# The prologue written as one order for each engine, and w2's low part on GpSimd

## The edit

The slots up to 3 are no longer made by the pipeline's slot function on TensorE, ScalarE, VectorE and GpSimd; each of them has a function `prologue` with an order of its own for the same calls, and SyncE keeps its slots. In them TensorE begins with 16 transposes of the identity that nothing reads, project_v of unit 0 writes the bank `mix`, w1's low part is made in two pieces with other work between, and w2 is split in two halves whose low parts GpSimd subtracts. The semaphore d_bcol becomes three. The loop and the end are as before. The diff, cut to its core (the later half of each prologue goes on in the same manner):

```diff
--- the shared pipeline
         def pipeline(eng, slot):
-            for s in range(-3, FIRST):
-                slot(UNIT * s, s % 2, lambda k: 0 <= s + k < NP, s)
+
             with eng.Fori(UNIT * FIRST, UNIT * LAST + 1, 2 * UNIT) as base:
-                slot(base, 0, lambda k: True, None)
-                slot(base + UNIT, 1, lambda k: True, None)
+                slot(base, 0, lambda k: True)
+                slot(base + UNIT, 1, lambda k: True)
             for s in range(LAST + 2, NP + 3):
-                slot(UNIT * s, s % 2, lambda k: 0 <= s + k < NP, s)
+                slot(UNIT * s, s % 2, lambda k: s + k < NP)
--- sync: as before, s from -2
+            for s in range(-2, FIRST):
+                slot(UNIT * s, s % 2, lambda k: s + k >= 0)
             pipeline(sp, slot)
--- gpsimd
+            def weight_low_plain(n, nth, k0, k1):
+                pool.wait_ge(a_whi, nth)
+                pool.tensor_tensor(lo[n][:, k0:k1, :], raw[n][:, k0:k1, :], hi[n][:, k0:k1, :].bitcast(F32),
+                                   ALU.subtract).then_inc(p_wlo, 1)
...
+            def prologue():
+                rstd1(0)
+                rstd1(1 * UNIT)
+                rstd1(2 * UNIT)
+                pool.wait_ge(d_bo, 1)
+                add_bo(0, 0)
+                scale_prob(0, 0)
+                scale_prob(0, 1)
+                rstd1(3 * UNIT)
+                weight_low_plain("w2", 7, 0, FC // 2)
+                add_bo(1 * UNIT, 1)
+                scale_prob(1 * UNIT, 0)
+                scale_prob(1 * UNIT, 1)
+                rstd2(0)
+                rstd1(4 * UNIT)
+                weight_low_plain("w2", 8, FC // 2, FC)
...
+                scale_prob(3 * UNIT, 1)
+                add_b2(2 * UNIT, 0)
+
+            prologue()
             pipeline(pool, slot)
--- tensor
-            def project_v(g):
+            def project_v(g, bank):
                 for j in range(GG):
                     for k in range(DC):
-                        mm = split_product_rows(att[:, 0, j * D:(j + 1) * D], nxT_hi[:, k, j * P:(j + 1) * P],
+                        mm = split_product_rows(bank[:, j * D:(j + 1) * D], nxT_hi[:, k, j * P:(j + 1) * P],
                                                 nxT_lo[:, k, j * P:(j + 1) * P], "wv", k, k == 0, k == DC - 1)
                 mm.then_inc(s_v, UNIT)
...
+            def prologue():
+                pe.wait_ge(p_ident, 1)
+                for _ in range(16):
+                    nc.tensor.transpose(att[:, 0, 0:P], ident[:, :], ident[:, :])
+                pe.wait_ge(dma_cols, 16)
+                pe.wait_ge(dma_w["wq"], 16)
+                bias_behind(mlp[:, 0:DC], "wq", 1, 0, DC).then_inc(s_bcol, 1)
+                pe.wait_ge(dma_w["wk"], 16)
+                bias_behind(mix[:, 0:DC], "wk", 1, 0, DC).then_inc(s_bcol, 1)
+                nx_transpose(0)
+                pe.wait_ge(dma_w["wv"], 16)
+                pe.wait_ge(d_bq, 2)
+                bias_behind(mlp[:, 0:DC], "wv", 1, 0, DC).then_inc(s_bcol, 1)
+                pe.wait_ge(d_nxT, 8)
+                project_qk(0, "wk", 1)
+                project_qk(0, "wq", 0)
+                pe.wait_ge(dma_w["wo"], 16)
+                pe.wait_ge(d_bv, 1)
+                bias_out()
+                scores(0)
+                pe.wait_ge(d_wlo, 3)
+                project_v(0, mix)
+                nx_transpose(1 * UNIT)
+                pe.wait_ge(dma_w["w1"], 16)
+                pe.wait_ge(d_bo, 1)
+                bias_quarter(2)
+                bias_quarter(3)
+                pe.wait_ge(d_nxT, 16)
+                project_qk(1 * UNIT, "wk", 1)
+                project_v(1 * UNIT, att[:, 0, :])
+                project_qk(1 * UNIT, "wq", 0)
+                pe.wait_ge(d_v, 16)
+                prob_transpose(0, 0, 0)
+                prob_transpose(0, 0, 1)
+                pe.wait_ge(a_qk, 12)
+                nx_transpose(2 * UNIT)
+                prob_transpose(0, 1, 0)
+                prob_transpose(0, 1, 1)
+                pe.wait_ge(d_probT, 8)
+                scores(1 * UNIT)
+                weigh_values(0, 0)
+                pe.wait_ge(d_nxT, 24)
+                project_qk(2 * UNIT, "wk", 1)
+                bias_quarter(1)
+                project_out(0)
+                pe.wait_ge(d_score, 16)
+                project_v(2 * UNIT, att[:, 0, :])
+                project_qk(2 * UNIT, "wq", 0)
+                pe.wait_ge(d_v, 24)
+                prob_transpose(1 * UNIT, 0, 0)
+                pe.wait_ge(a_qk, 20)
+                nx_transpose(3 * UNIT)
+                prob_transpose(1 * UNIT, 0, 1)
+                prob_transpose(1 * UNIT, 1, 0)
+                prob_transpose(1 * UNIT, 1, 1)
+                bias_quarter(0)
+                pe.wait_ge(d_nxT, 32)
+                project_qk(3 * UNIT, "wk", 1)
+                pe.wait_ge(a_qk, 24)
+                n2_transpose(0)
+                scores(2 * UNIT)
+                weigh_values(1 * UNIT, 1)
+                pe.wait_ge(d_n2T, 8)
...
+            prologue()
             pipeline(pe, slot)
--- scalar
+            def prologue():
+                act.wait_ge(dma_cols, 16)
+                weight_high("wq", 0, 0, DC)
+                weight_high("wk", 0, 0, DC)
+                nxT_high(0)
+                weight_high("wv", 0, 0, DC)
+                weight_high_plain("wo", 0, DC)
+                k_out(0)
+                q_out(0)
+                softmax(0, 0)
+                nxT_high(1 * UNIT)
+                softmax(0, 1)
+                softmax(0, 2)
+                softmax(0, 3)
+                k_out(1 * UNIT)
+                q_out(1 * UNIT)
+                nxT_high(2 * UNIT)
+                weight_high("w1", 2, 0, 1)
+                weight_high("w1", 2, 1, 2)
+                weight_high_plain("w2", 0, FC // 2)
+                oT_high(0)
+                softmax(1 * UNIT, 0)
+                softmax(1 * UNIT, 1)
+                softmax(1 * UNIT, 2)
+                softmax(1 * UNIT, 3)
+                k_out(2 * UNIT)
+                nxT_high(3 * UNIT)
+                q_out(2 * UNIT)
+                n2T_high(0)
+                weight_high_plain("w2", FC // 2, FC)
+                act.wait_ge(s_score, 24)
+                k_out(3 * UNIT)
+                oT_high(1 * UNIT)
+                softmax(2 * UNIT, 0)
...
+            prologue()
             pipeline(act, slot)
--- vector, slot of before
...
-                if s == 0:
-                    weight_low_plain("wo", 4, 0, DC)
-                if s == 1:
-                    weight_low("w1", 5, 2)
-                    weight_low_plain("w2", 6, 0, FC)
                 if has(-1):
                     ln2_apply(before)
...
--- vector
+            def prologue():
+                dve.wait_ge(dma_cols, 16)
+                ln1_stats(0, 0)
+                weight_low("wq", 1, 0, 0, DC)
+                ln1_apply(0, 0)
+                bias_column(0, mlp[:, 0:DC], d_bq)
+                scale_bq()
+                bias_column(1, mix[:, 0:DC], d_bk)
+                weight_low("wk", 2, 0, 0, DC)
+                nxT_low(0)
+                ln1_stats(1 * UNIT, 1)
+                edges(0)
+                bias_column(2, mlp[:, 0:DC], d_bv)
+                ln1_apply(1 * UNIT, 1)
+                weight_low("wv", 3, 0, 0, DC)
+                ln1_stats(2 * UNIT, 0)
+                dve.wait_ge(dma_rows, 16)
+                row_bo()
+                score_max(0, 0)
+                score_max(0, 1)
+                score_max(0, 2)
+                score_max(0, 3)
+                nxT_low(1 * UNIT)
+                edges(1 * UNIT)
+                ln1_apply(2 * UNIT, 0)
+                sums_inverse(0, 0)
+                v_out(0, 0, mix)
+                v_out(1 * UNIT, 1, att[:, 0, :])
+                sums_inverse(0, 1)
+                ln1_stats(3 * UNIT, 1)
+                probT_out(0, 0, 0)
+                probT_out(0, 0, 1)
+                probT_out(0, 1, 0)
+                probT_out(0, 1, 1)
+                ln1_apply(3 * UNIT, 1)
+                weight_low_plain("wo", 4, 0, DC)
+                nxT_low(2 * UNIT)
+                score_max(1 * UNIT, 0)
+                score_max(1 * UNIT, 1)
+                oT_low(0)
+                score_max(1 * UNIT, 2)
+                score_max(1 * UNIT, 3)
+                weight_low("w1", 5, 2, 0, 1)
+                sums_inverse(1 * UNIT, 0)
+                residual(0, 0)
+                v_out(2 * UNIT, 0, att[:, 0, :])
+                ln2_stats(0)
+                sums_inverse(1 * UNIT, 1)
+                ln1_stats(4 * UNIT, 0)
+                probT_out(1 * UNIT, 0, 0)
+                probT_out(1 * UNIT, 0, 1)
+                probT_out(1 * UNIT, 1, 0)
+                nxT_low(3 * UNIT)
+                probT_out(1 * UNIT, 1, 1)
+                ln2_apply(0)
+                weight_low("w1", 6, 2, 1, 2)
+                edges(2 * UNIT)
+                n2T_low(0)
+                score_max(2 * UNIT, 0)
```

(199 more changed lines are left out.)

40 lines of the change are left out of this document (7 added, 33 removed).

## The program it belongs to

```python
nx = _ln(x, ln1_g, ln1_b)
q = (nx @ wq + bq).reshape(b, s, H, HD).transpose(0, 2, 1, 3)    # k, v likewise; H = 8, HD = 32
bias = jnp.where(adj_matrix > 0, 0.1 * edge_attr_matrix * adjf, -jnp.inf)[:, None]   # edge_attr is adj
scores = jnp.einsum('bhqd,bhkd->bhqk', q, k) / np.sqrt(HD) + bias
attn = jax.nn.softmax(scores, axis=-1)
out = jnp.einsum('bhqk,bhkd->bhqd', attn, v)
out = out.transpose(0, 2, 1, 3).reshape(b, s, d)
x1 = residual + (out @ wo + bo)
n2 = _ln(x1, ln2_g, ln2_b)
mlp = jax.nn.gelu(n2 @ w1 + b1, approximate=False) @ w2 + b2      # w1: 256 x 1024, w2: 1024 x 256
return x1 + mlp
```

## The kernel as it stood

| | |
|---|---|
| time, median of 3 runs | 743.91 us |
| the profiled execution's own time | 742.87 us |
| its span | 741.1 us |
| TensorE matmuls busy | 720.8 us (97%) |
| VectorE busy | 605.6 us (82%) |
| ScalarE busy | 487.4 us (66%) |
| GpSimd busy | 281.6 us (38%) |
| the chain of work that ended last | TensorE 92%, VectorE 3%, DMA 1%, ScalarE 1% |

### Its profile

The page is one execution under the profiler, slowest core; times in us unless marked ns, Lnnn a source line. Parts: engine busy times, 40 slices in busy tenths (PEclk is TensorE's granted clock), DMA queues, the critical chain, the costliest instruction groups (busy, mean ns, idle before and its releaser), DMA issues.

```text
span 741.1 us, 22059 instructions
## 1 busy us (share of the span) xinstructions
PE 720.8 (97%) x7484; PEld 703.5 (95%) x7484; DVE 605.6 (82%) x2160; ACT 487.4 (66%) x1574; POOL 281.6 (38%) x328
## 2 busy tenths in 40 slices
PE   6879999999999999999999999999999999999998
PEld 6768999999999999999999999999999999999998
DVE  4898879878788887879888788987879888877874
ACT  3656777656676765777766577765667676667731
POOL 1364422344432344432334442334443234443420
PEclk9999999999999999999999999999999999999999
DMA  8011111111110011111101111011111001111000
GB/s 284 24 37 37 52 48 27 29 49 50 50 50 21 28 50 50 50 50 28 42 28 50 50 50 36 30 34 50 50 50 50 21 28 51 37 37 30 16 16 30
DMA packets 37539, 33.23 MB, mean 45 GB/s; under 512 B 2304, under 2 KB 37120, under 8 KB 37504
## 3 DMA queue, kind: packets, MB, share of 16 engines
q1 hardware_dynamic: 36416, 31.74, 14.2%
q10 hardware_dynamic: 1088, 1.05, 0.4%
HBM read 24.39 MB, written 8.39 MB: 44 GB/s over the span
## 4 chain that ended last, share of the span: by engine, by line
PE 92%; DVE 3%; DMA 1%; issue 1%; ACT 1%; SPq 1%; POOL 0%; DVEq 0%; ACTq 0%; POOLq 0%
PE step L154 29%; PE mlp L159 25%; PE att L329 7%; PE mix L154 6%; PE mix L159 6%; PE att L159 5%; PE att L320 5%; PE mix L340 4%; PE step L356 3%; PE step L294 2%; DMA x_in<-in_x_dram 1%; DVE sneg L639 1%; ACT prob L534 1%; SPq L186 0%; DVE probT L650 0%
## 5 line engine op out<-in xcount | busy, mean ns | idle before, releaser
L259 POOL TENSOR_TENSOR prob<-prob,rinv 128x512 f32<-128x512 f32 x128 | 130.5, 1041 | 400.7 <-DVE rinv L646 400.7
L534 ACT ACTIVATE prob<-sneg,mneg 128x128 f32<-128x128 f32 x512 | 198.4, 391 | 4.1 <-DVE mneg L639 2.6
L159 PE MATMUL mlp<-w_lo,h_hi 128*128 128x256 f32 x512 | 147.0, 287 | 0.0
L159 PE MATMUL mlp<-w_hi,h_hi 128*128 128x256 f32 x512 | 144.8, 283 | 0.0
L159 PE MATMUL mlp<-w_hi,h_lo 128*128 128x256 f32 x512 | 144.7, 283 | 0.0
L526 ACT ACTIVATE h<-step,bias_col 128x256 f32<-128x256 f32 x192 | 79.0, 472 | 86.5 <-DVE h_lo L588 43.5
L639 DVE CUSTOM_DVE_ANT_0 sneg<-att,edge_bias 128x128 f32<-128x128 f32 x512 | 114.6, 284 | 0.8 <-issue 0.8
L154 PE MATMUL step<-n2T_hi,w_lo 128*128 128x256 f32 x384 | 111.0, 289 | 1.5 <-ACT qT L512 1.5
L588 DVE TENSOR_TENSOR h_lo<-h,h_hi 128x512 fp32r<-128x512 f32 x128 | 98.6, 771 | 15.2 <-DVE h_hi L683 3.2
L154 PE MATMUL step<-n2T_hi,w_hi 128*128 128x256 f32 x384 | 108.5, 283 | 0.0
L154 PE MATMUL step<-n2T_lo,w_hi 128*128 128x256 f32 x384 | 108.3, 282 | 0.0
(11 more groups left out here) (105 smaller groups left out, 1908.8 us busy)
## 6 DMA issues: line engine op xcount, KB each, us to landing
x_in<-in_x_dram SPq DMA_DIRECT2D x32, 256.0 KB, 2.7
x_res<-in_x_dram SPq DMA_DIRECT2D x32, 256.0 KB, 2.7
out_dram<-y SPq DMA_DIRECT2D x32, 256.0 KB, 2.2
adj_in<-in_adj_dram SPq DMA_DIRECT2D x32, 128.0 KB, 2.5
w_raw<-in_L_gnn_w_dram SPq DMA_DIRECT2D x2, 1024.0 KB, 10.8
wq_raw<-in_L_gnn_wq_dram ACTq DMA_DIRECT2D x1, 256.0 KB, 3.9
wk_raw<-in_L_gnn_wk_dram ACTq DMA_DIRECT2D x1, 256.0 KB, 4.2
wv_raw<-in_L_gnn_wv_dram ACTq DMA_DIRECT2D x1, 256.0 KB, 5.2
```

The costliest lines, as they stand in the source:

```text
L159: mm = nc.tensor.matmul(psum, l, r[:, k, :], start=first and t == 0, stop=last and t == 2, skip_group_check=skip)
L259: pool.tensor_tensor(prob[:, j, heads, :], prob[:, j, heads, :], rinv[:, j, heads].unsqueeze(2).to_broadcast([P, 4, P]), ALU.mult).then_in ...
L534: e = act.activation(prob[:, j, hh, :], sneg[:, j, hh, :], ACT.Exp, bias=mneg[:, j, hh:hh + 1], scale=-1.0, accum_out=lsum[:, j, hh:hh + 1])
```

## A guess before measuring

TensorE was taken as the bound, with some 16 us within reach in the first 80 us. Gains of 1.5 us by the second scores and 5 us behind 46 us gave 743.9 - 6.5 = 737.4 us, range 733 to 742.

## Measured

The edit saved 1.1% of the run time.

| | before | after |
|---|---|---|
| time, median of 4 runs | 743.77 us (742.34 to 744.27) | 735.96 us (735.11 to 737.28) |
| span of the profiled execution | 741.1 us | 734.1 us |
| TensorE busy in the first 80 us | 63.20 us | 74.66 us |
| VectorE busy in the first 80 us | 61.37 us | 64.04 us |

The ratio is 0.9892, with a 95% interval of 0.9875 to 0.991: 1.1% faster, 7.8 us.

A forecast was written before the change was run, and what follows sets the result against it.

The forecast's parts named there:

- After 80 us TensorE never stops, so what is won ahead of it moves the end: Loop and tail: TensorE busy 640.00 us of 640, so each microsecond saved in the first 80 us moves the end by one.
- Little early on, 1.5 us by the second scores, one bias quarter among them: Start up to the second scores: 1.5 us won, since VectorE's third statistics wait for an x tile until 18.00 us.
- Some 4 us of slow matmuls are within reach, and the warming transposes win some of it early: Early TensorE work: about 29 slow matmuls cost 2.7 us, bias products perhaps 1.5; gains from warming transposes partly lost again.
- The larger part lies in the weights' stretch, 5 us of 9: Behind 46 us: VectorE's w1 and w2 subtractions delay n2; spreading them and starting the MLP earlier wins 5 of 9 us.
- GpSimd takes w2's part: First 80 us: w2's low part, 2.28 us on VectorE, goes to GpSimd, idle over half of that time.
- The way to a slower time, lists that wait on each other: First units: in-order engine lists stack up waits, TensorE idles some 8 us more, time 745.5 us; slower given chance 0.05.

## Afterwards

### Why the prediction came out right in size and half wrong in cause

The main cause of the measured 7.8 us (743.77 to 735.96) is that TensorE no longer runs out of work between 33 and 80 us. Its filling work, the MLP of the first unit, starts at 53.0 us and not at 63.1; its idle time there falls from 6.5 to 1.8 us, and a slow restart that cost an estimated 1.2 us is gone. Together that is 5.9 of the 7.0 us by which the profiled execution got shorter.

Two hindrances stood one behind the other in front of the MLP, and the change takes both away. VectorE subtracted the weights' low parts for 6.4 us in one stretch (1.6 us of it lost beside GpSimd's additions) ahead of n2 of unit 0, the layer norm's output that the MLP multiplies. And ScalarE gave out q of unit 3, whose bank the MLP reuses, only behind the whole softmax of unit 2. Each undone alone in the changed kernel cost about three quarters of the gain: 741.6 us with the weights bunched again, 741.8 us with k and q of unit 3 behind the softmax again, against 736.0. In the old order, giving the weights' low parts the places of the new one brought nothing in the median (743.6 us, with runs from 740.9 to 745.8); with k and q of unit 3 ahead of most of the softmax as well, it was 739.35 us, 3.9 less than before.

The profiled executions split it more finely. In four of them the x tile of the third unit landed at nearly the same time (17.77 to 18.00 us), and their spans are 741.1 us for the old kernel, 739.1 with the weights' low parts placed, 737.1 with q ahead as well, and 734.1 for the whole change. By these single executions the weights are worth 2 us, q another 2 and the rest of the order 3; by the medians the first step is worth none and the rest some 4. So the two together are worth about 4 us by either count, and how they share it stays open. Of the rest, the traces show that the bias quarters of w1 (products that fold the norm's offset through a quarter of w1), the transposes of n2 and the k product of unit 3 stand ahead of the third scores, in time in which TensorE used to wait, but no run took these apart. Nor was the first v product in its other bank, or the semaphore made three, run alone; they act ahead of 33 us, where 1.1 us was won in all.

The start of the MLP is a sign and not a measure of the gain. With q behind the softmax in the new order it started at 58.3 us and the time was 741.8; with both hindrances out of the old order it started later, at 58.9, and the time was 739.35. In the first TensorE had waited 5.36 us and restarted at a granted clock of 0.51; in the second it did neither.

Point by point:

- "After 80 us TensorE never stops, so what is won ahead of it moves the end": held. The scores of unit 4 came 7.03 us earlier, and the span ended 7.0 us earlier.
- "Little early on, 1.5 us by the second scores, one bias quarter among them": held nearly. They came 0.12 us earlier with one bias quarter (0.95 us) more behind them, 1.1 us in all. The x tile did hold the start: it landed at 17.8 us, as before at 18.0. The waits up to 33 us shrank by more, 3.1 us with the warming transposes set aside, but the new slow stretch took an estimated 1.6 us of that back.
- "Some 4 us of slow matmuls are within reach, and the warming transposes win some of it early": failed. With them the matmuls still took 0.41 us up to 16 us, and 0.41 us came back behind the wait at 23.3 us, at a granted clock of 0.52. Left out, the time was 737.0 us and the ratio to before 0.9896 against 0.9892, with intervals that overlap. Their 3.68 us only make TensorE look busier: of the 11.5 us that its idle time shrank in the first 80 us they are a third. The slow stretch of 2.81 us behind the old wait for n2 went, but that of 3.5 us at 23.3 us came (an estimated 1.2 us won and 1.6 lost): on balance nothing was won at the slow level, and the gain is shorter waits.
- "The larger part lies in the weights' stretch, 5 us of 9": the size was near (5.9 us were won between 33 us and the loop with the quarter set aside, 7.03 - 1.1), the cause was half of it. The 9 us are not in the trace: TensorE was idle 4.86 us between 46 and 80 us, and with the slow restart that makes about 6; even from 33 us on it is 7.7. So nearly all of what was there came, and not half of it. The step that failed is the one that put the price on VectorE's stretch and passed over the wait of 1.5 us for q of unit 3 as a small one. A wait that is short because another stands ahead of it is not a small hindrance: with n2 early, q was the gate, and put back in the new order it held TensorE for 5.36 us.
- "GpSimd takes w2's part": it does, and the effect is small. In the old order it brought 1.6 us (741.7 us); in the new one its return to VectorE cost 0.9 us by the medians (736.9 us), with intervals that overlap, so there it is not shown to be more than none.
- The way to a slower time, lists that wait on each other: TensorE did wait 0.92 us for nxT_lo of unit 1 behind the sixteen row maxima, and 1.1 us for v, far from the 8 us that this way needed.

The two errors, nothing from the warming where I counted some, and more from the interleaving, went opposite ways. That 737.4 us came so near to 735.96 is in part luck.

### What to carry to other kernels

In the ramp of a pipeline, ask which work fills the bound engine in the steady state, and trace everything that stands ahead of its first piece, on every engine: there may be two gates in series, and removing the first shows only the second. A one-time job (splitting weights) on a helper engine has its price at the value that stands behind it in that engine's list, so move it behind the value that is waited for; here a piece put merely earlier stood in front of the next such value and gained nothing (743.9 us). Undoing one part in the new kernel and doing one part in the old are both needed: here each part looked like nearly everything by the first kind of run and like little or nothing by the second.

### What the runs showed of the hardware

- The same two subtractions of w1 took 4.09 us on VectorE in the old kernel while GpSimd added rows beside them, and 2.48 us in the changed kernel with the weights bunched again, while it did not. GpSimd's own addition for unit 0 took 2.26 us there, for the next unit 1.46 us. From the kernel before, VectorE and GpSimd:

```profile
46.59 4.09 DVE L699 SCALAR_TENSOR_TENSOR w_lo<-w_raw,cols_in,w_hi 128x1024 fp32r<-128x1024 f32 x2
```

```profile
46.11 1.26 POOL L246 TENSOR_TENSOR x_res<-x_res,bo_row 128x512 f32<-128x512 f32 x1
47.34 2.26 POOL L252 TENSOR_TENSOR x_b<-x,rows_in 128x512 f32<-128x512 f32 x1
```

  The Trainium skill, "SBUF — State Buffer", section "Who interferes with whom", says that a VectorE instruction with two inputs in SBUF contends with a GpSimd instruction that reads SBUF, and it calls the shared pair of ports an exclusive lock. This trace agrees that they hold each other up: 1.6 us more for two instructions. In the changed kernel no GpSimd addition lies beside w1's pieces (1.28 us each), but VectorE's nx at 53.90 us, an instruction that reads one large tile, took 2.23 us beside two of them, against 0.73 us elsewhere: VectorE still loses time beside GpSimd's additions, in another place.

- 16 transposes (3.68 us) and the products behind them, with hardly a gap, did not bring TensorE to its upper level: up to 16 us the matmuls took 0.41 us, with the transposes or without. The profile gives the granted clock as 1.00 there. Yet 0.41 us is what the same matmuls take in the old kernel's stretch from 53.6 to 56.4 us, where it gives 0.50 (1.2 GHz). So I take the durations to tell the level at the start, and not that column; this rests on the equal durations, and no run tested it. From the changed kernel, and then from the old one:

```profile
5.30:16.00 10.70, 10.66 (x50) 10.58 (x51) 7.37 (x25) 3.99 (x10) 2.34 (x4) 1.00 1.07 345
```

```profile
13.49 0.41 PE L155 MATMUL step<-nxT_hi,wk_hi 128*128 128x256 f32 x1
```

```profile
53.60:56.40 2.80, 2.80 (x13) 2.80 (x14) 2.80 (x19) 1.61 (x7) 0.00 (x0) 0.50 0.00 0
```

```profile
54.92 0.41 PE L154 MATMUL step<-nxT_hi,wk_hi 128*128 128x256 f32 x1
```

- The changed kernel fell back to the slow level at 23.3 us (granted clock 0.52) behind 1.8 us of products with one moving column and 0.92 us without work.

- The mean granted clock differed between runs of one kernel: with the weights placed as in the new order, but in the old one, it was 0.991 at 745.82 us and 1.0 at 740.87 us. These five microseconds are more than most of the differences studied here. Another thing that varies between executions is the landing of the third unit's x tile, which came between 17.21 and 18.98 us in the ten profiled executions and holds up the first row maxima. What decides either in a given run was not tried.
